# The start-up of a one-layer language model tower: fronts of batches 1 and 2 ahead of the scores of batch 0, six-slot split tensor, later split of the expert weights

### What is the reference?

```python
h = embeddings[x]                                   # (8, 256, 256)
n = layernorm(h)
q, k, v = split(n @ w_qkv)                          # 16 heads of 16
q, k = rope(q), rope(k)
attn = softmax(q @ k.T * hd ** -0.5)                # per head, 256 x 256
h = h + (attn @ v) @ w_proj
n = layernorm(h)
chosen = argmax(n @ gate_w.T)                       # one of 8 experts per token
h = h + n + onehot(chosen) * (n @ expert_w[e].T)
```

### What was edited?

The fronts of batches 0, 1 and 2 are written out as a prologue in front of the loop of steps, which now begins at step -1; of batches 1 and 2 only the last parts stay in the slots (tables ONE and TWO). The prologue uses other PSUM banks for some of their parts. `parts` has six slots instead of four: the high parts are copied a second time, so that a restacking takes six transfers of two neighbouring slots each, into every third row of `stacks`. S of batch 0 uses one pair of banks as the other batches do. `ew_raw` shares the memory of `ew_l` instead of that of `late_stacks`, and the expert weights are split in step 1 instead of step -1. The gathers come in another order.

```diff
...
         wp_h = sb("wp_h", [P, C, D], F32R)
         wp_l = sb("wp_l", [P, C, D], F32R)
         ew_h = sb("ew_h", [P, C, N_EXP * D], F32R)
+        with nc.sbuf_tensor("ew_raw", [P, C, N_EXP * D], F32) as ew_raw:
+            pass
         ew_l = sb("ew_l", [P, C, N_EXP * D], F32R)
...
         qk = sb("qk", [P, NT, 4, HD, 8])
-        parts = sb("parts", [P, 2, 4, N], F32R)
-        Q_LOW, Q_HIGH, K_HIGH, K_LOW = range(4)
-        with nc.sbuf_tensor("ew_raw", [P, C, N_EXP * D], F32) as ew_raw:
-            pass
-        late_stacks = sb("late_stacks", [P, 8, 2, N], F32R)
-        stacks = [sb(f"stacks{i}", [P, 8, 2, N], F32R) for i in range(2)] + [late_stacks]
+        parts = sb("parts", [P, 2, 6, N], F32R)
+        HIGHS, LOWS, HIGHS_AGAIN = slice(0, 2), slice(2, 6, 3), slice(4, 2, -1)
...
         FRONT = dict(stats=-8, norm=-6, x=-5, x_low=-4, qk0=-3, qk1=-1, rotate0=-2, rotate1=0, t0=1, low0=2, t1=3, low1=4, v=5)
         EARLY = dict(stats=-8, norm=-6, x=-5, x_low=-4, qk0=-3, qk1=-2, rotate0=-2, rotate1=-1, t0=0, low0=1, t1=1, low1=2, v=3)
-        SECOND = dict(stats=-13, norm=-13, x=-12, x_low=-11, qk0=-10, qk1=-9, rotate0=-9, rotate1=-8, t0=-6, low0=-5, t1=-5,
-                      low1=-4, v=-3)
+        ONE = dict(t0=0, low0=0, t1=1, low1=1)
+        TWO = dict(t0=0, low0=1, t1=1, low1=2)
...
         def front(k, what):
-            table = SECOND if k == 1 else EARLY if early(k) else FRONT
-            return SLOTS * (k - 2) + table[what]
+            table = {1: ONE, 2: TWO, 3: EARLY}.get(k, FRONT)
+            return SLOTS * (k - 2) + table[what] if k and what in table else None
...
         def steps(step):
-            for b in range(-3, NB + 2):
+            for b in range(-1, NB + 2):
                 step(b, b % 2)
...
-        def score_pair(b, v):
-
-            return t_pair if b == 0 and v % 2 else s_pair
+        def x_bank(k):
+            return m_bank if k in (1, 2) else f_bank
+
+        def turned_bank(k, t):
+            return t_bank[t] if k == 1 else front_bank(k, t)
+
+        def v_bank(k):
+            return o_bank if k < 3 else f_bank
...
 
-                wait(sp, qkl_ok, b * NT + NT)
+                wait(sp, qkh_ok, b * NT + NT)
                 wait(sp, t_ps, (b - STACKS) * NH + NH)
-                for half in range(2):
-                    r = 64 * half
-                    both = stacks[b % STACKS][r:r + HD, :, :, :].bitcast(F32)
-                    sp.dma_start(both.rearrange("d j k n -> d j (k n)"),
-                                 parts[:, half, Q_HIGH:K_HIGH + 1, :].bitcast(F32)).then_inc(stack_in, 16)
-                    for i, (q_part, k_part) in enumerate(((Q_LOW, K_HIGH), (Q_HIGH, K_LOW))):
-                        for k, part in enumerate((q_part, k_part)):
-                            at = r + (i + 1) * HD
-                            sp.dma_start(stacks[b % STACKS][at:at + HD, :, k, :].bitcast(F32),
-                                         parts[:, half, part, :].bitcast(F32)).then_inc(stack_in, 16)
+                for i in range(3):
+                    if i == 1:
+                        wait(sp, again_ok, b * NT + NT)
+                        wait(sp, qkl_ok, b * NT + NT)
+                    for half in range(2):
+                        r = 64 * half
+                        sp.dma_start(stacks[b % STACKS][r + i:r + KS:3, :, :, :].bitcast(F32).rearrange("d j k n -> d j (k n)"),
+                                     parts[:, half, 2 * i:2 * i + 2, :].bitcast(F32)).then_inc(stack_in, 16)
...
                     maximum(b, 1)
-                if b == 0:
-                    sp.wait_ge(ew_l_ok, 8)
-                    ones_rows(2)
...
                 ones_rows(i)
+            restack(0)
             steps(step)
             sp.wait_ge(out_ok, 16 * (NB + 1))
...
-                        gather(3)
                     if s == 6 and b in (-1, 0):
                         gather(2 * b + 6)
                         gather(2 * b + 7)
-                    if s == 6 and b == -1:
-                        gate_weights()
-                    if s % 2 and b == -1:
+                    if s % 2 and b == 1:
                         expert_weights([s // 2])
                 if b == NB + 1:
                     finish(b - 2)
 
-            gather(0)
-            gather(1)
+            for j in range(3):
+                gather_tile(j)
+            f_rs_of(0)
+            gather_tile(3)
+            f_rs_of(1)
+            rotated_sum(0, 0)
+            rotated_sum(0, 1)
+            gather(2)
+            f_rs_of(2)
+            rotated_sum(1, 0)
+            rotated_sum(1, 1)
+            gate_weights()
+            rotated_sum(2, 0)
+            rotated_sum(2, 1)
+            gather(3)
             steps(step)
...
             def x_transpose(b):
-                wait(pe, v_ok, b)
+                if b == 2:
+                    wait(pe, xl_ok, b)
+                elif b >= 3:
+                    wait(pe, v_ok, b)
+                    wait(pe, qkl_ok, b * NT)
                 wait(pe, f_normed, b * NT + NT)
                 for c in range(C):
                     for t in range(NT):
                         k = (c * NT + t) * P
-                        m = tr(f_bank[:, k:k + P], xn[:, t, c * P:(c + 1) * P], ident[:, :])
+                        m = tr(x_bank(b)[:, k:k + P], xn[:, t, c * P:(c + 1) * P], ident[:, :])
                 m.then_inc(xt_ps, 1)
...
             def project_v(b):
-                wait(pe, qkl_ok, b * NT + NT)
-                for t in range(NT):
-                    m = product(f_bank[:, t * D:(t + 1) * D], lambda c: x_h[:, c, t, :], lambda c: x_l[:, c, t, :],
+                if b >= 3:
+                    wait(pe, qkl_ok, b * NT + NT)
+                else:
+                    wait(pe, v_ok, b)
+                for t in range(NT):
+                    m = product(v_bank(b)[:, t * D:(t + 1) * D], lambda c: x_h[:, c, t, :], lambda c: x_l[:, c, t, :],
                                 lambda c: wqkv_h[:, c, 2 * D:3 * D], lambda c: wqkv_l[:, c, 2 * D:3 * D])
                 m.then_inc(v_ps, 1)
 
...
                     wait(pe, xl_ok, b + 1)
+                    if b == 1:
+                        wait(pe, qkl_ok, 1)
+                    elif b == 2:
+                        wait(pe, roped, 1 * 2 * NT + 2)
+                elif b == 2:
+                    wait(pe, roped, 1 * 2 * NT + 4)
                 elif early(b):
                     wait(pe, qkl_ok, b * NT)
...
             def max_transpose(b, u):
 
                 wait(pe, o_ok, (b - 1) * GROUPS + (4 if u else 1 if maxima_slot(b) == 9 else 2))
+                if b == 0 and u == 0:
+                    pe.wait_ge(v_ok, 3)
                 wait(pe, ml_ok, b * 2 + u + 1)
                 for t in range(NT):
...
             def t_scores_wait(b, v, half):
                 if v == 0 and b == 0:
-                    pe.wait_ge(ones_in, 64)
+                    pe.wait_ge(ones_in, 96)
                     pe.wait_ge(wp_l_ok, 1)
                     pe.wait_ge(gw_l_ok, 1)
-                    pe.wait_ge(max_ok, NH)
-                if v == 0 and b == 2:
-                    pe.wait_ge(ones_in, 96)
+                    pe.wait_ge(qkl_ok, 2 * NT)
+                    pe.wait_ge(filled, VALS)
                 if v % 4 == 0:
...
                     for t in range(NT):
                         for k in batches(front, f"t{t}", g_at):
-                            qk_transpose(k, t)
+                            if k > 1:
+                                qk_transpose(k, t)
...
             pe.wait_ge(ident_ok, 1)
+            x_transpose(0)
+            project_qk(0, 0)
+            project_qk(0, 1)
+            project_v(0)
+            x_transpose(1)
+            qk_transpose(0, 0)
+            qk_transpose(0, 1)
+            project_qk(1, 0)
+            project_qk(1, 1)
+            project_v(1)
+            x_transpose(2)
+            qk_transpose(1, 0)
+            qk_transpose(1, 1)
+            project_qk(2, 0)
+            project_qk(2, 1)
+            project_v(2)
             pe.wait_ge(identr_ok, 1)
-            pe.wait_ge(filled, VALS)
             steps(step)
...
             def x_high(b):
                 wait(act, xt_ps, b + 1)
-                copy(x_h[:, :, :, :].rearrange("p c t n -> p (c t n)"), f_bank[:, :]).then_inc(xh_ok, 1)
+                wait(act, v_ps, b)
+                copy(x_h[:, :, :, :].rearrange("p c t n -> p (c t n)"), x_bank(b)[:, :]).then_inc(xh_ok, 1)
...
-                copy(vals[b % VALS][:, :, :, 0:HD], f_bank[:, :].rearrange("p (t h d) -> p t h d", t=NT, h=NH)).then_inc(v_ok, 1)
+                copy(vals[b % VALS][:, :, :, 0:HD], v_bank(b)[:, :].rearrange("p (t h d) -> p t h d", t=NT, h=NH)).then_inc(v_ok, 1)
...
+                wait(act, stack_in, b * 96)
+                copy(parts[:, :, HIGHS, t * P:(t + 1) * P].rearrange("p i k n -> p k i n"),
```

(110 more changed lines are left out.)

### What does the profiler show before the change?

The page is one execution under the profiler, slowest core; times in us unless marked ns, Lnnn a source line. Parts: engine busy times, 40 slices in busy tenths (PEclk is TensorE's granted clock), DMA queues, the critical chain, the costliest instruction groups (busy, mean ns, idle before and its releaser), DMA issues.

```text
span 335.9 us, 5461 instructions
## 1 busy us (share of the span) xinstructions
PE 280.2 (83%) x2000; PEld 200.0 (60%) x2000; DVE 244.5 (73%) x595; ACT 118.4 (35%) x245; POOL 84.7 (25%) x96
## 2 busy tenths in 40 slices
PE   0457281877698899999999899989999999999894
PEld 0345170555465577766776677667766766667673
DVE  8353254678769887988798879887988885657763
ACT  3012131246354544434443444344434453441000
POOL 5235248472201310222032303220210121120211
PEclk9995755589979999999999999999999999999999
DMA  3619699009809608800790079008900000000000
GB/s 112 254 45 129 71 104 104 0 11 119 83 3 125 68 0 101 92 4 31 99 93 5 31 101 93 2 31 101 94 28 8 0 4 33 2 1 33 0 31 31
DMA packets 16197, 19.13 MB, mean 57 GB/s; under 512 B 2524, under 2 KB 13607, under 8 KB 16044
## 3 DMA queue, kind: packets, MB, share of 16 engines
q1 hardware_dynamic: 15404, 18.25, 38.6%
q0 software_dynamic: 768, 0.55, 1.3%
HBM read 5.30 MB, written 2.10 MB: 22 GB/s over the span
## 4 chain that ended last, share of the span: by engine, by line
PE 41%; DVE 23%; issue 11%; POOL 9%; DMA 7%; SPq 4%; ACT 3%; POOLq 0%; DVEq 0%; ACTq 0%
PE e_bank L419 13%; PE f_bank L419 7%; PE o_bank L536 6%; DVE acc L885 5%; DVE neg_max L806 4%; POOL qk L345 3%; PE t_pair L501 3%; DMA stacks<-parts 3%; DMA stacks<-max_rows 3%; SPq L284 3%; PE s_pair L419 2%; POOL h L332 2%; PE m_bank L548 2%; PE m_bank L419 2%; POOL res L363 1%
## 5 line engine op out<-in xcount | busy, mean ns | idle before, releaser
L687 ACT ACTIVATE probs<-t_pair 128x512 f32<-128x512 f32 x128 | 69.7, 597 | 91.4 <-PE t_pair L501 90.9
L806 DVE TENSOR_REDUCE neg_max<-s_pair 128x2 f32<-128x512 f32 x120 | 76.7, 681 | 14.0 <-PE s_pair L473 14.0
L419 PE MATMUL e_bank<-ew_h,y_h 128*128 128x512 f32 x92 | 40.4, 439 | 4.6 <-DVE acc L881 2.7
L501 PE MATMUL t_pair<-stacks 50*128 50x256 f32 x192 | 35.1, 310 | 3.9 <-DMA stacks<-max_rows 1.9
L885 DVE SCALAR_TENSOR_TENSOR acc<-e_bank,mask,acc 128x256 f32<-128x256 f32 x66 | 28.8, 477 | 11.3 <-PE e_bank L419 10.9
L501 PEld LDWEIGHTS t_pair<-stacks 50*128 50x128 f32 x192 | 24.4, 186 | 20.7 <-issue 17.1
L419 PE MATMUL e_bank<-ew_h,y_l 128*128 128x512 f32 x92 | 36.3, 395 | 0.0
L419 PE MATMUL e_bank<-ew_l,y_h 128*128 128x512 f32 x92 | 36.3, 395 | 0.0
L536 PE MATMUL o_bank<-probs,vals 128*32 128x256 f32 x512 | 35.1, 393 | 1.3 <-ACT max_rows L662 1.3
L473 PE MATMUL s_pair<-stacks 48*128 48x256 f32 x176 | 35.1, 325 | 0.4 <-DVE neg_max L806 0.4
L345 POOL TENSOR_TENSOR qk<-rope_a,rope_b 128x512 f32<-128x512 f32 x16 | 20.7, 1292 | 54.8 <-DVE rope_b L793 54.8
(11 more groups left out here) (123 smaller groups left out, 557.0 us busy)
## 6 DMA issues: line engine op xcount, KB each, us to landing
stacks<-parts SPq DMA_DIRECT2D x48, 128.0 KB
stacks<-parts SPq DMA_DIRECT2D x12, 256.0 KB
ew_raw<-in_expert_w SPq DMA_DIRECT2D x1, 2048.0 KB, 7.9
late_stacks<-parts SPq DMA_DIRECT2D x16, 128.0 KB
out<-res SPq DMA_DIRECT2D x8, 256.0 KB, 2.1
late_stacks<-parts SPq DMA_DIRECT2D x4, 256.0 KB
probs<-in_w_qkv SPq DMA_DIRECT2D x2, 384.0 KB, 3.4
stacks<-max_rows SPq DMA_DIRECT2D x24, 8.0 KB
```

The source lines that it names most:

```text
L419: m = mm(o, a(c), w(c), start=(n == 0), stop=(n == 3 * C - 1))
L501: m = mm(t_pair[:, half, c * N:(c + 1) * N], stacks[b % STACKS][r:r + KM, pair, 1, c * P:(c + 1) * P], stacks[b % STACKS][r:r + KM, pair, ...
L687: nc.scalar.activation(probs[:, (2 * v + half) % RING, :, :].rearrange("p c n -> p (c n)"), t_pair[:, half, :], ACT.Exp, scale=SCALE).then ...
L806: v.tensor_reduce(neg_max[:, k // 4, :, 4 * half + k % 4], score_pair(b, k)[:, half, :].rearrange("p (t n) -> p t n", t=NT), AX.X, ALU.max ...
```

### What were the times without the change?

| what | value |
|---|---|
| time, median of 3 runs | 340.52 us (337.9 to 340.59) |
| the profiled execution's own time | 337.72 us |
| its span in the profile | 335.9 us |
| mean granted TensorE clock | 0.933 of full |
| TensorE (PE) busy | 280.2 us, 83% |
| VectorE (DVE) busy | 244.5 us, 73% |
| ScalarE (ACT) busy | 118.4 us, 35% |
| GpSimd (POOL) busy | 84.7 us, 25% |

### What did the forecast say?

The prediction took no engine at work to bound the kernel where the change acts, but waits around the restackings; 340.5 less 16 for step 1's earlier start plus 1.5 for the weight split gave 326 us, range 318 to 335.

### What happened to the run time?

The edit saved 3.0% of the run time.

| | before | changed |
|---|---|---|
| time, median (range) | 339.34 us (337.9 to 340.59, 4 runs) | 329.04 us (327.48 to 331.04, 4 runs) |
| profiled execution: time, span | 337.72 us, 335.9 us | 331.04 us, 329.2 us |
| step 0: first exponentials start | 68.54 us | 59.49 us |
| step 1: first exponentials start | 92.60 us | 85.01 us |
| step 2: first exponentials start | 119.10 us | 112.51 us |

The ratio is 0.9701, with a 95% interval from 0.9617 to 0.9785: 10.3 us faster.

A forecast was written before the change was run, and what follows sets the result against it.

The forecast's parts named there:

- the steps from step 2 on: Steps after step 1: claimed to be bound by TensorE and to stay as they were.
- its largest term: At the start of step 1: 16 us earlier, near 76 us where it was 92.
- its transfer time: Restacking in six transfers of 768 2 KB pieces: estimated at 12.5 us, where it had taken 16.7.
- Step 0 starts 12 us earlier, near 56: Start-up: restacking 1 lands near 55 us with the maxima's rows behind it, so step 0 starts near 56, 12 us earlier.
- Step 1 starts 16 us earlier, at 76: End of step 0: restacking 2 lands near 75.5 us, so step 1 starts near 76 instead of 92.
- Its own terms, 56, some 6 and 12.5: Landing of restacking 2: step 0 starts near 56 us, the restacking starts some 6 us in and takes 12.5 us.
- no engine at work as the bound: Where the change acts, in the start-up through step 0: waits for restackings and row maxima bound the kernel, not working engines.
- Fewer pieces make a restacking faster, 12.5 us: Restacking: the same 1.5 MB in 768 pieces, not 1280, takes 12.5 us, as pieces count more than bytes.
- The expert split costs 1.5 us in step 1: Step 1: eight pieces of the expert weight split return on ScalarE and GpSimd, charged at 1.5 us.

### Why the forecast held in size and missed in its terms

The main cause of the measured 10.3 us (339.34 to 329.04, ratio 0.9701) is the order of the fronts. With the new order alone, the old restacking (the DMAs that move the split q and k into the rows the scores read) put back in full, the kernel took 330.71 us beside 338.20 before; with the new restacking alone, in the old order, 337.50 beside 338.48. Before, the normalization of batch 2 stood behind the expert split and four gathers in GpSimd's queue, as the chain of waits before shows (`ew_l` is the split, `h` a gather, `f_rs` and `xn` the normalization):

```profile
46.64 1.03 POOL ew_l L369
...
50.51 1.02 POOL h L332
51.53 0.30 issue
51.83 1.00 POOL h L332
...
55.69 1.21 POOL ew_l L369
...
57.18 0.74 POOL f_rs L340
57.91 0.03 issue
57.94 1.69 DVE xn L774 x2
```

So TensorE had 6.89 us without work in the middle of the scores of batch 0, and step 0, which starts with the transposed scores of batch 0, began at 68.03 us. With that front written out ahead of the scores, it begins at 58.69. That the split now lies in a later step is not what makes the gain: put back into its old step, behind the new prologue, it left the time at 329.85 us. The new banks and memory places, which came with the order, were not tried apart from it.

The prediction, 326 us in a range of 318 to 335, had the direction and the stretch right, and the steps from step 2 on did stay (216.8 us left before, 216.7 after). Its gain was 14.5 us where 10.3 was measured, its largest term rested on a misread wait and its transfer time on a cause that is not there; that the sum came within 3 us is in part luck. Point by point:

- *Step 0 starts 12 us earlier, near 56.* It was 9.3 us. The row maxima of batch 0 ended at 55.8 instead of 53.5, with TensorE at half clock beside them, and the restacking of batch 1, which ran beside the gathers of batches 3 to 7, landed at about 57 instead of 55, with the row maxima behind it: TensorE waited 3.66 us for them.
- *Step 1 starts 16 us earlier, at 76, when the restacking of batch 2 has landed, because step 0 had ended on a transfer of 9.20 us.* This step failed: it was 7.6 us (92.00 to 84.41). The 9.20 us in the chain of waits are the transfer's duration; TensorE worked through most of it and waited for the last 1.85 us. Without that wait step 0 took 22.1 us, and the forecast left it 20. (Its own terms, 56, some 6 and 12.5, add up to 74.5 for the landing, not the 75.5 that it used.) The landing came near the forecast, at about 77 us, but nothing waited for it: the prediction had no engine at work as the bound, and in step 0 it was TensorE, busy 22.94 of 25.3 us. The step became longer, 25.7 us, for TensorE did it at half clock until 82 us. Two other runs bear the clock out, though each differs in more than the clock: with the restacking cut into ten transfers, which moved no slower, the step took 22.4 us by its first exponentials instead of 25.5, in a run whose clock was up for good from about 75 us, and step 1 began 10.8 us earlier than before; with filler matmuls in front, and most of the step at 2.4 GHz, it took 20.5 us. The fillers cost more than that in the scores themselves, 334.36 us in all. The Trainium skill (TensorE: Matmul & The Clock Gate, "Part 1: The HAM clock gate") says that a gate passes half or all of the clock's pulses by how busy the engine has lately been, and that the place of the switch varies between runs of the same kernel. The traces agree on the two levels, with granted clocks of 0.50 and 1.00, and the runs of the changed kernel do differ in their mean clock, from 0.931 to 0.953. Why the clock rose when it did is not shown here: it stayed at half until 82 us with TensorE busy 19.94 of the 22.3 us from 58.7 to 81.
- *Fewer pieces make a restacking faster, 12.5 us.* The size was near (about 10 us undisturbed, 12.5 beside gathers), by luck, for the mechanism was wrong. Ten transfers of mostly 1 KB pieces into every third row moved 152 GB/s over the 10.5 us of a restacking, the same as six of 2 KB; six into blocks of 16 neighbouring rows moved 123, ten into such blocks 118. It is the spread over the rows that counts, and the kernel with six transfers into neighbouring rows took 334.12 us. The Trainium skill (SBUF — State Buffer, "Door 1: The DMA port swizzle") says that a transfer's bandwidth depends on how many ports its partitions reach; by its formula, an estimate, 16 neighbouring rows here reach four ports and every third of 48 rows eight. The direction agrees, the ratio is 1.24 and not 2; that ports are the reason is not shown by itself.
- *The expert split costs 1.5 us in step 1.* Step 1 did take 1.0 us more (27.5 after 26.5), but a wait for GpSimd is in it. Before, TensorE's wait at the head of step 1 let the rotation of batch 3 get done, and both of its transposes followed the first scores at once; now the second one waits 1.57 us for GpSimd's sum, which begins at 85.89. The run with the new restacking alone shows it without the split in step 1: there too TensorE came to step 1 without waiting, waited the same 1.57 us at the second transposes, and the step took 27.9 us, with the clock at half for some 3 us at its head as before. Of the split, the first piece holds ScalarE from 90.28 to 90.80 us, in front of the second exponentials; from these on the step took 21.7 us, 21.9 before. With the split moved out it took 27.9 us, but with 3.5 us at half clock at its head (86.5 to 90.0 us) that the changed kernel did not have, so what the first piece costs was not measured alone.

The traces put 6.7 us between the two spans, the 7.6 at the start of step 1 less the 1.0 in it, where the medians moved by 10.3: the trace before is of a run of 337.72 us, below its median, and that of the changed kernel of its longest run, 331.04 us.

### What carries over to other kernels?

A transfer's length in a chain of waits is not the wait that can be taken away: read the idle time in front of the engine that it released, and ask how long that engine worked meanwhile. The granted clock of the stretch behind a change can take part of the gain back (25.5 us for a step that took 22.4 with an earlier rise), so read it there, and not only the busy share; and compare two steps only after looking at the clock of each, as the step with the expert split moved out shows (27.9 us, 3.5 of them at half clock). Before cutting the number of DMA pieces, try where they land.

### What did the runs show of the hardware that was not expected?

- 1.5 MB from SBUF to SBUF took about 10 us as 1280 pieces and as 768 when each transfer wrote every third row (152 GB/s both), 13 us or more when it wrote 16 neighbouring rows (123 and 118 GB/s), with the DMA engines shown busy all that time in either case (share 1.00 to 1.09).
- The changed kernel's runs spread by 3.6 us (327.48 to 331.04) with the mean granted clock between 0.953 and 0.931; the last rise to full clock in step 0 lies at 82 us in its trace and at 75 in that of the kernel with ten transfers.
- TensorE, busy 19.94 of the 22.3 us from 58.7 to 81 us, was granted half its clock throughout.
